# One-hots of source places kept in HBM and loaded again; other PSUM shares in the weighted spreadings of a graph kernel

### What is the reference?

```python
h = relu(layernorm(x)); x = x + L0(h, w, b, src, dst, edge_weight)       # msgs = edge_weight * (h @ w)[src]
h = relu(layernorm(x)); x = x + L1(h, ...)                               # gated messages, summed by src
h = relu(layernorm(x)); x = x + L2(h, edge_weight, edge_index)           # two weighted propagations
h = relu(layernorm(x)); x = x + L3(h, edge_index, weight, bias)          # Chebyshev, three propagations

def spmm(edge_index, edge_weight, x, n):
    src, dst = (edge_index[0], edge_index[1])
    msgs = x[src] * edge_weight[:, None]
    return jax.ops.segment_sum(msgs, dst, num_segments=n)
```

### Which lines change?

The first spreading (`extra`) still loads places and compares them; SyncE stores each one-hot chunk to a new HBM tensor, `src_onehots`. The five later ones load these chunks straight into a ring of six (three buffers where places were, three where one-hots were) and compare nothing. The weighted ones of the five have two PSUM banks for rows in place of three and six for what is left in place of four; VectorE weighs a unit in its own slot (LAG 0 in place of two units) and takes its third term four slots behind weighing's unit in place of five; the matmul against the identity that stood before a unit's rows writes into the bank of what is left instead. VectorE's copies in the plain ones come in their own chunk, not one chunk later.

```diff
--- before.py
+++ after.py
@@ -119,6 +119,7 @@
     sent_dram = nc.dram_tensor("src_places_weights_and_blocks", [NBLK, SENT], F32).ap()
     srel_dram = nc.dram_tensor("src_places", [NG * B, P], BF16).ap()
     drel_dram = nc.dram_tensor("dst_places", [NG * B, P], BF16).ap()
+    oh_dram = nc.dram_tensor("src_onehots", [NG // CH * P, CH * B * P], BF16).ap()
     delta_dram = nc.dram_tensor("shift_of_blocks", [W, W], F32).ap()
     evs_dram = nc.dram_tensor("dst_embedding", [P, W * G], F32).ap()
     types_dram = nc.dram_tensor("table_types", [NT, 2 * G], F32).ap()
@@ -1155,6 +1156,8 @@
         x_times, x_first, x_rest, x_second, x_third, x_extra = (
             sem(f"exp_{n}") for n in ("weighted", "first", "less_first", "second", "third", "extra"))
         x_row = sem("exp_block_rows")
+        x_keep = sems("exp_onehots_kept", RS)
+        onehots_of = oh_dram.rearrange("(c p) e -> c p e", p=P)
         n_exp, n_unit, n_out, n_weighted = [0], [0], [0], [0]
         n_ring = [0] * RC
 
@@ -1180,7 +1183,7 @@
             bo, bw = n_out[0], n_weighted[0]
             (n_weighted if weighted else n_out)[0] += UT * TURNS // (1 if weighted else 2)
 
-            RP = RS if extra or not weighted else RC
+            RP = RS if extra else RC
             per_turn = RC // RP
             ba = n_ring[0:RP]
             for c in range(RP):
@@ -1188,15 +1191,25 @@
             bc = e * RC * TURNS
             flat = table[:, :, :, :].rearrange("p w j f -> p (w j f)")
             with ExitStack() as s:
-                places = scoped(s, f"exp_places{e}", [P, RP, CH * B * P], BF16)
-
-                onehot = h1_flat[:, 0:RS * CS * P // 2].bitcast(BF16).rearrange("p (q n e) -> p q n e", q=RS, e=P)
+                places = scoped(s, f"exp_places{e}", [P, RS, CH * B * P], BF16)
+
+                ring = h1_flat[:, 0:RS * CS * P // 2].bitcast(BF16).rearrange("p (q n) -> p q n", q=RS)
+
+                def held(c):
+
+                    q = c % RP
+                    return ring[:, q, :] if extra else places[:, q, :] if q < RS else ring[:, q - RS, :]
+
+                def onehot(c, n):
+                    return held(c)[:, n * P:(n + 1) * P]
                 stage = scoped(s, f"exp_stage{e}", [P, RC, CH, length], F32 if extra else BF16)
                 row_d = scoped(s, f"exp_block_rows{e}", [P, RC, CH], I32)
 
                 HALVES = 1 if weighted and not extra else 2
-                NW = (2 if extra else 3) if weighted else NU
-                NL = 4
+                NW = 2 if weighted else NU
+                NL = 4 if extra else 6
+                LAG = UC if extra else 0
+                BEHIND = LAG + NL - 1 - (not extra)
                 got = s.enter_context(nc.psum_tensor(f"exp_rows{e}", [P, NW, HALVES, 512], F32))
                 if weighted:
 
@@ -1216,14 +1229,32 @@
                 with nc.Block() as block:
                     @block.sync
                     def _(sp):
+                        def keep_onehots(i, c):
+                            lone_wait(sp, x_oh, i * RC + (c + 1))
+                            sp.dma_start(onehots_of[bass.ds(i * RC + c, 1), :, :].rearrange("c p e -> p (c e)"),
+                                         held(c)).then_inc(x_keep[c % RS], 16)
+
                         def turn(i, first):
                             for c in range(RC):
-                                if c >= RP or not first:
-                                    lone_wait(sp, x_oh, i * RC + (bc + c + 1 - RP))
-                                sp.dma_start(places[:, c % RP, :],
-                                             srel_row[:, bass.ds((i * RG + c * CH) * (P * B), CH * P * B)
-                                                      ].to_broadcast([P, CH * P * B])).then_inc(x_ld[c % RP], 16)
+                                if extra:
+                                    if c >= RP:
+                                        keep_onehots(i, c - RP)
+                                    elif not first:
+                                        keep_onehots(i - 1, c - RP + RC)
+                                    sp.dma_start(places[:, c % RP, :],
+                                                 srel_row[:, bass.ds((i * RG + c * CH) * (P * B), CH * P * B)
+                                                          ].to_broadcast([P, CH * P * B])).then_inc(x_ld[c % RP], 16)
+                                else:
+                                    if not first:
+                                        lone_wait(sp, x_mm, i * UT + (bu + (c + 1 - RC) * UC))
+                                    sp.dma_start(held(c), onehots_of[bass.ds(i * RC + c, 1), :, :].rearrange(
+                                        "c p e -> p (c e)")).then_inc(x_ld[c], 16)
                         turns(sp, TURNS, turn)
+                        if extra:
+                            for c in range(RC - RP, RC):
+                                keep_onehots(TURNS - 1, c)
+                            for q in range(RS):
+                                sp.wait_ge(x_keep[q], TURNS * AGAIN * 16)
 
                     def before(u, d):
                         return (u - d) // UC % RC, (u - d) % UC
@@ -1244,9 +1275,17 @@
                         def turn(i, first):
                             for c in range(RC):
                                 ws = windows(PE_ENGINE, win_s, i * RG + c * CH, CH)
-                                pe.wait_ge(x_oh, i * RC + (bc + c + 1))
+                                if extra:
+                                    pe.wait_ge(x_oh, i * RC + (c + 1))
+                                else:
+                                    lone_wait(pe, x_ld[c], i * 16 + (ba[c] + 1) * 16)
                                 for n in range(UC):
                                     u = c * UC + n
+                                    if weighted and not extra:
+                                        if u >= NL or not first:
+                                            lone_wait(pe, x_third, i * UT + (bw + u + 1 - NL))
+                                        pe.matmul(times[:, u % NL, :], ident_b[:, :], flat[:, 0:512],
+                                                  start=True, stop=True)
                                     if u >= NW or not first:
 
                                         if weighted:
@@ -1255,7 +1294,7 @@
                                                 lone_wait(pe, x_extra, i * UT + (u + 1 - NW))
                                         else:
                                             lone_wait(pe, x_out[u % 2], i * (UT // 2) + (bo + u // 2 + 1 - NW // 2))
-                                    if weighted:
+                                    if extra:
 
                                         pe.matmul(got[:, u % NW, 0, :], ident_b[:, :], flat[:, 0:512],
                                                   start=True, stop=True)
@@ -1263,7 +1302,7 @@
                                         half = n * per + a
                                         g = half // 2
                                         for k in range(BH):
-                                            of = onehot[:, c % RS, half * BH + k, :]
+                                            of = onehot(c, half * BH + k)
                                             if weighted:
                                                 for j in range(3):
                                                     last = pe.matmul(
@@ -1307,8 +1346,8 @@
                             dve.wait_ge(x_ld[c % RP], (i * per_turn + (ba[c % RP] + c // RP + 1)) * 16)
                             if c >= RS or not first:
                                 dve.wait_ge(x_mm, i * UT + (bu + (c + 1 - RS) * UC))
-                            dve.tensor_scalar(onehot[:, c % RS, :, :].rearrange("p n e -> p (n e)"),
-                                              places[:, c % RP, :], pcol1[:, :], None,
+                                dve.wait_ge(x_keep[c % RS], (i * AGAIN + c // RS) * 16)
+                            dve.tensor_scalar(held(c), places[:, c % RP, :], pcol1[:, :], None,
                                               ALU.is_equal).then_inc(x_oh, 1)
 
                         def weigh(i, first, c, n):
@@ -1330,11 +1369,12 @@
                                               ALU.subtract).then_inc(x_third, 1)
 
 
-                        steps = ((UC + 3, third_term), (UC, weigh))
+                        steps = ((BEHIND, third_term), (LAG, weigh))
 
                         def turn(i, first):
                             for c in range(RC):
-                                compare(i, first, c)
+                                if extra:
+                                    compare(i, first, c)
                                 for n in range(UC):
                                     u = c * UC + n
                                     if weighted:
@@ -1343,19 +1383,14 @@
                                                 step(i, first, *before(u, d))
```

(11 more changed lines are left out.)

### What did one profiled run look like?

One profiled execution on the slowest core, in us unless ns is written; L12 is line 12 of the kernel. 1 busy time (PEld: TensorE's weight loads), 2 busy tenths in 40 slices (PEclk: granted clock), 3 DMA queues, 4 the chain that ended last, 5 costly groups with the idle time before them and its releaser, 6 DMA issues. The chain is left out here.

```text
span 17394.8 us, 600694 instructions
## 1 busy us (share of the span) xinstructions
PE 11466.3 (66%) x198691; PEld 9328.6 (54%) x198692; DVE 12230.5 (70%) x26117; ACT 7562.5 (43%) x21623; POOL 7890.6 (45%) x7745
## 2 busy tenths in 40 slices
PE   5687777777302666867767566766676676667667
PEld 4566666666301455645546455655565565555556
DVE  9666666666432666789986766676678777777776
ACT  0211111111121455744446444754475466466466
POOL 0677777777775344013330155025503712721730
PEclk8756666666555999988889899999997698688689
DMA  7444444444575776879989676777688988988987
GB/s 322 125 122 123 121 122 123 123 123 123 137 174 100 253 283 219 306 267 339 335 251 295 216 265 244 262 269 265 228 284 295 381 273 310 381 282 299 380 292 242
DMA packets 1859937, 4155.28 MB, mean 239 GB/s; under 512 B 363666, under 2 KB 800368, under 8 KB 1859046
## 3 DMA queue, kind: packets, MB, share of 16 engines
q1 hardware_dynamic: 1422502, 3117.90, 56.1%
q0 software_dynamic: 437168, 1034.15, 15.7%
q10 hardware_dynamic: 144, 1.60, 0.0%
HBM read 2981.78 MB, written 1731.22 MB: 271 GB/s over the span
## 5 line engine op out<-in xcount | busy, mean ns | idle before, releaser
L1410 POOL DMA_INDIRECT messages<-exp_stage,exp_block_rows x3384 | 3516.7, 1039 | 5498.3 <-DVE exp_stage L1329 2879.9
L814 POOL DMA_INDIRECT records<-rec,row_i x3125 | 3167.8, 1014 | 1440.4 <-issue 886.8
L1552 PEld LDWEIGHTS sum_sums<-sum_slots,sum_onehot 128*128 128x128 bf16 x94752 | 2566.9, 96 | 1157.9 <-issue 1129.4
L1552 PE MATMUL sum_sums<-sum_slots,sum_onehot 128*128 128x48 bf16 (+1 forms) x94752 | 2725.6, 183 | 700.7 <-DVE h L1478 546.3
L1509 ACT ACTIVATE sum_onehot<-iota_b,sum_late_places 128x128 bf16<-128x128 bf16 x5922 | 1944.5, 391 | 791.7 <-PE sum_sums L1552 746.8
L1275 PE MATMUL exp_rows<-tab,h 128*128 x13536 | 1457.2, 283 | 950.8 <-ACT exp_stage L1390 718.0
L1275 PEld LDWEIGHTS exp_rows<-tab,h 128*128 128x128 bf16 x13536 | 1241.8, 125 | 1166.0 <-issue 1149.1
L1329 DVE TENSOR_TENSOR exp_stage<-exp_times,exp_stage 128x384 bf16<-128x384 f32 x1692 | 942.1, 557 | 1118.7 <-ACT exp_stage L1374 1117.2
L1269 PEld LDWEIGHTS exp_rows<-tab,h 128*128 128x128 bf16 x40608 | 1521.7, 99 | 228.6 <-issue 36.2
L1269 PE MATMUL exp_rows<-tab,h 128*128 x40608 | 1620.5, 192 | 0.1
L637 ACT COPY rec<-emeta 128x40 f32 (+1 forms) x625 | 140.2, 224 | 3213.9 <-DMA records<-rec,row_i 3213.9
(11 more groups left out here) (301 smaller groups left out, 23389.6 us busy)
## 6 DMA issues: line engine op xcount, KB each, us to landing
sum_slots<-messages SPq DMA_DIRECT2D x1692, 576.0 KB, 5.2
exp_places<-src_places SPq DMA_DIRECT2D x1692, 512.0 KB
messages<-zeros SPq DMA_DIRECT2D x624, 390.0 KB
sum_slots<-messages SPq DMA_DIRECT2D x282, 600.0 KB, 5.4
l_places<-dst_places SPq DMA_DIRECT2D x282, 512.0 KB, 6.2
recc<-records SPq DMA_DIRECT2D x282, 448.0 KB, 4.4
l_gate<-records SPq DMA_DIRECT2D x282, 448.0 KB
records<-fill SPq DMA_DIRECT2D x219, 576.0 KB, 9.3
```

Of the source, the lines that this page charges most:

```text
L814: pool.indirect_dma_start(rec_dram, bass.IndirectOffsetOnAxis(ap=row_i[:, g, k:k + 1], axis=0), rec[:, g, k, :], None).then_inc(put[g], 16)
L1410: pool.indirect_dma_start(lines, bass.IndirectOffsetOnAxis(ap=row_d[:, c, g:g + 1], axis=0), stage[:, c, g, :], None, element_offset=0 if ...
L1552: last = pe.matmul(sums[:, c % RS, g, 0:width], onehot[:, c % RS, g * B + k, :], of[:, n * width:(n + 1) * width], start=n == 0, stop=n == ...
```

### How fast was the old version?

| | |
|---|---|
| time, median of 3 (us) | 17399.39 (17397.68 to 17445.35) |
| profiled execution, time / span (us) | 17396.62 / 17394.8 |
| PE busy | 11466.3 us (66%) |
| DVE busy | 12230.5 us (70%) |
| ACT busy | 7562.5 us (43%) |
| POOL busy | 7890.6 us (45%) |
| DMA bytes | 4155.28 MB, mean 239 GB/s |

### What did the forecast say?

The prediction took a ring of waits between VectorE and ScalarE, not an engine, to bound the weighted spreadings, and DMA and message stores the plain ones. Weighted -450, plain 0, first +107: about -345 us, 17055 us, range 16880 to 17270.

### What happened to the run time?

Change in run time: -2.4%.

| | before | after |
|---|---|---|
| time, median (us) | 17436.53 (17387.28 to 17459.06, 8 runs) | 17015.71 (16973.21 to 17053.46, 8 runs) |
| ratio | | 0.9763 (95% interval 0.9743 to 0.9783) |
| profiled span (us) | 17394.8 | 16973.8 |

The same stretches as in the earlier trace rows, of the kernel after: first, weighted and plain spreading. Columns: PE, PEld, DVE, ACT, POOL busy (instructions), granted clock, DMA share, GB/s.

What follows compares the result with a forecast made beforehand.

Steps and rivals of the forecast that it cites:

- the ring: Weighted spreadings: VectorE's weighing, ScalarE's two terms and VectorE's third term wait in turn; 2.09 us of instructions against 1.95 measured.
- the later third term: Weighted spreadings: a third term asked for a whole unit later than its second term opens the closed wait.
- the six banks: Weighted spreadings: six PSUM banks for what is left let the third term come a whole unit later.
- the removed compare: Weighted spreadings: VectorE loses 743 ns every two units and then needs 1.11 us a unit.
- Weighted spreadings: The two weighted spreadings: a unit falls from 1.95 to 1.55 us; 0.40 x 1128 units = -450 us.
- four candidates for the new limit: Weighted spreadings, needs per unit after the change: VectorE 1.11, ScalarE about 1.0, TensorE 1.31, DMA 1.52 us.
- First spreading: First spreading: an added 512 KB store per two units takes a unit from 2.24 us up by 0.19: +107 us.
- Plain spreadings: Three plain spreadings: buffers are held until message stores land, VectorE is not waited for; removing compares gives about 0.
- The sum: Whole kernel: -450 + 0 + 107 = about -345 us, 17055 us.

### Why was the prediction right, and where its terms were off?

- **The main cause.** The kernel became 421 us faster in the profiled spans (ratio 0.9763), and 403 us of it are the two weighted spreadings, because VectorE takes a unit's third term four slots after weighing it in place of three. (A unit is one group of 128 x 8 slots, 564 in each spreading; here a slot is one step of an engine's loop over the units.) The kernel before with that one number changed took 0.9783 of its time, and each weighted spreading about 897 us in place of 1099; the changed kernel with only that number put back took 1.000 of the kernel before. Before, one slot was a closed round: VectorE weighs a unit, ScalarE takes its first term and then the second term of the unit two older, and VectorE's next third term needed exactly that one. From start to start these steps took 0.59, 0.38, 0.52 and 0.48 us in the trace before, the whole 1.96 us of a unit. One slot more between them and the round spans two slots. (The description of the change counts the old five units from the loop's slot and the new four from the weighing; counted from the weighing both times, the third term moved from three units behind to four, so it comes later and not sooner.)
- **What the prediction said of this round** was right: it read the ring from ScalarE's wait for the weighing and VectorE's wait for the second term (277.1 of 900 us, 0.0 after), and named the later third term as what opens it. But it tied that to the six banks and set the removed compare beside it. Neither was needed for the gain: with three banks for rows, four for what is left and all compares in place, the weighted spreadings took 897.0 and 895.6 us. And the compare had filled VectorE's wait: with it gone but the ring closed, a unit took 1.95 us again, and that wait grew from 92.2 to 141.8 us in 300. With the ring open and the compares kept VectorE had no slack left (260.3 of 300 us busy, the rest pauses of 0.2 us), so at a pace faster than 1.59 us a unit the compare would count; that was not run.
- **Weighted spreadings: forecast 1.55 us a unit, -450 us; measured 1.59 us over the whole (1.62 in the middle) and -403 us.** The mis-sized term. The prediction took 1.55 us, just above the largest of its four candidates for the new limit (VectorE 1.11, ScalarE 1.0, TensorE 1.31, DMA 1.52 us). The limit was TensorE, whose work was 1.23 us a unit and which also stopped at the start of each chunk, where it loads the chunk's window numbers into registers: 0.80 us a chunk, 72.4 of 300 us, 0.39 us a unit. With TensorE always multiplying window 0 and loading none of these numbers a unit took 1.38 us in the middle and the DMA engines stood at 1.00. With half the one-hot bytes it took 1.53 us, so transfers add less. A sign of it was in the trace before: in 900 us of a weighted spreading the weight load at the start of a chunk sat idle for 208.4 us, 230 times, for "issue" (a wait whose cause the profile doesn't show).
- **First spreading: forecast +107 us; measured +50 us.** The prediction took the DMA time of a unit (0.78 x 2.24 = 1.75 us), added 0.64 us for the new store of one-hots and 0.04 us because saturated engines are not perfectly used. The DMA share did rise from 0.78 to 1.00, and VectorE's compares waited 89.5 of 900 us for places to land in place of 5.1 us, so transfers set the pace there now. But a unit took 2.32 us over the whole, so the store added about 0.57 us of DMA time and not 0.64, and nothing came on top. The +50 us are there in every kernel with the store and absent in the one without it; no run took out the store alone.
- **Plain spreadings: forecast 0; measured -59 us in all.** Here the mechanism was wrong. The prediction read ScalarE's wait for message stores as a limit by transfers, for which the compare would not matter. But in the traces before GpSimd, which issues these stores, never waited: its 564 scatters (592 us in the first of the three) and the pauses of 0.30 to 0.31 us between them (172 us) are the whole 763 us of it, though the DMA engines showed a share of 0.98 to 1.00. A compare on VectorE lengthens GpSimd's scatters: 119 to 132 of 564 took over 1100 ns before, none after, and compares of no use put back into them brought the long scatters back, cost 34 us in each spreading and took every longer pause of GpSimd away again. Only after the change do transfers matter: GpSimd then waits 24 us in a spreading, and with half the one-hot bytes it took 719 us in place of 743, GpSimd's own pace.
- **The sum** is closer than its terms. They missed by +47 us (weighted), -57 us (first) and -59 us (plain), signs partly against each other, so that -345 us stood against -421 us. That is luck in part.
- **The one-hots in HBM as such** brought nothing here: all of the change but the later third term took 17404.26 us against 17408.37 us. +50 us in the first spreading and about -60 us in the plain ones cancel.

### What carries over to other kernels?

When no engine is above 80% and two engines wait for each other in turn, write down for one slot who waits for which older unit; a software pipeline's distance is then the first number to change, before any work is removed or any buffer added, and a run with that number alone tells what the rest of a change is worth. Work that sits inside a wait of its own engine buys nothing when it goes. When a ring opens, look for the next limit also in stops that no busy time shows, such as register loads at a chunk's start. And before a stage is put down to transfers, look at the engine that issues them: if all its pauses are equally short, it is the limit, however full the DMA engines look and whoever waits for the stores.

### What did the runs show of the hardware?

- A VectorE compare of 128 x 2048 bf16 and GpSimd's indirect DMA hold each other up. In the weighted spreadings before, each of the 273 scatters (of 564) over 1100 ns overlapped a compare in time, the longest 1495 ns; those that met none averaged 970 ns. Nearly all of these compares began 0.2 to 0.3 us after the scatter's start; they took their usual 743 ns, and the scatter ended 0.12 us after them. In the first spreading it was the other way round: the compares that met a scatter began 0.5 to 0.6 us after its start and averaged 938 ns, those that met none 744, and the scatters stayed at 974. The Trainium skill, "SBUF — State Buffer", section "Who interferes with whom", says that a `tensor_scalar` in a two-port mode and GpSimd's descriptor writing take the same port pair and that issue order decides who blocks. The traces agree that either can block the other; but the order that counts is not that of the two instructions' starts, since a compare that began 0.2 us after a scatter still held it up. No view names the mode in which the compare ran.
- With nothing to wait for, GpSimd issued one scatter every 1.28 us in a plain spreading: 0.97 us of work and a pause of 0.31 us (half the one-hot bytes, 563 pauses, all alike). A DMA share of 0.98 to 1.00 stood beside this engine as the real limit in the plain spreadings before.
- TensorE's stop at a chunk's start was longer where more was transferred: 72.4 us in 90 waits (0.80 us) at a DMA share of 0.92, and 58.9 us in 96 waits (0.61 us) at 0.74, with half the one-hot bytes. Whether the load itself or another wait at that place grows was not tried.
